# First-layer expert weights split by GpSimd during the stage before, into the memory of the attention output; first routing roots loaded in that stage

### What is the reference?

```python
def _L0_ffn_ref(hidden_states, gate_w, gate_bias, fc1_w, fc2_w, w1, w2, shared_up_w, shared_down_w):
    H, LAT, INTER, E, G, TOPK_G, TOP_K = (256, 128, 128, 32, 4, 2, 8)
    x = hidden_states.reshape(-1, H)
    logits = jnp.einsum('th,eh->te', x.astype(jnp.float32), gate_w)
    scores = jax.nn.sigmoid(logits)
    sb = scores + gate_bias
    grp = sb.reshape(T, G, E // G)
    group_scores = jax.lax.top_k(grp, 2)[0].sum(-1)
    _, gidx = jax.lax.top_k(group_scores, TOPK_G)
    gmask = jax.nn.one_hot(gidx, G, dtype=sb.dtype).sum(1)
    masked = jnp.where(gmask[:, :, None] > 0, grp, -jnp.inf).reshape(T, E)
    _, topi = jax.lax.top_k(masked, TOP_K)
    wsel = jnp.take_along_axis(scores, topi, axis=1)
    wsel = wsel / wsel.sum(-1, keepdims=True) * ROUTED_SCALE
    cw = jnp.zeros((T, E), jnp.float32).at[jnp.arange(T)[:, None], topi].add(wsel)
    x_lat = x @ fc1_w.T
    h = relu2(jnp.einsum('tl,eil->eti', x_lat, w1))
    h = h * cw.T[:, :, None]
    y_lat = jnp.einsum('eti,eli->tl', h, w2)
    routed = y_lat @ fc2_w.T
    shared = relu2(x @ shared_up_w.T) @ shared_down_w.T
    return (shared + routed).reshape(orig_shape)

x = x + _L0_attn_ref(_layernorm(x, axis=-1), ...)
x = x + _L0_ffn_ref(_layernorm(x, axis=-1), ...)
x = x + _L1_attn_ref(_layernorm(x, axis=-1), ...)
x = x + _L1_ffn_ref(_layernorm(x, axis=-1), ...)
```

### Which lines change?

- The split of `W1` moves into the front stage. SyncE loads its four parts of eight experts there, the third and fourth into the buffers that the first two leave, and GpSimd makes both halves of each part. They are written to the memory of `AO`, whose first half has been read by then; part q waits until chunk 4 + q of `AO` has been transposed. `AO` is freed after the experts stage, and `W1H` and `W1L` lie over it.
- Two parts of `W2` are loaded in the front stage in place of one; ScalarE splits their high parts at the start of the experts stage, as before. The last two are loaded and split in the experts stage, as before, but without `W1` beside them.
- The first quarter of the spread roots of chunk 0 is loaded in the front stage, after the store of the roots of chunk 5, into the raw buffers that `W1` has left. The experts stage loads 63 quarters.
- In the front stage the second chunk's split of `AO` is done before the first chunk's normalisation, the last chunk's routing is ordered differently among the residual sums on VectorE, and the last chunk's transposed roots get a bank of their own.

```diff
 NW = LAT + SHARED
 
 
-def front_phase(nc, a, AO, X, LH, LL, first_w, roots, ident, out, odd, rows):
+WG = 8
+
+
+def front_phase(nc, a, AO, X, LH, LL, w1, w2, wraw, fc2, W1H, W1L, roots, ident, out, odd, rows):
 
     E, G, N = EXPERTS, GROUPS_E, PER_GROUP
...
             sp.dma_start(down[:], a["L0_ffn_shared_down_w"].rearrange("(s p) n -> p s n", p=P)).then_inc(down_in, 16)
             sp.dma_start(bias_b[:, 0, :], a["L0_ffn_gate_bias"].rearrange("(o e) -> o e", o=1).to_broadcast([P, E]))\
                 .then_inc(bias_in, 16)
-            for to, source in first_w:
-                sp.dma_start(to, source).then_inc(first_in, 16)
+            for q in range(2):
+                sp.dma_start(wraw[:, q], w1[:, q * WG:(q + 1) * WG, :]).then_inc(w1_in[q], 16)
+            for q in range(2):
+                sp.dma_start(wraw[:, 2 + q], w2[:, q * WG:(q + 1) * WG, :]).then_inc(w2_in, 16)
+            sp.dma_start(fc2[:], a["L0_ffn_fc2_w"]).then_inc(w2_in, 16)
             sp.wait_ge(zeroed, 1)
             sp.dma_start(out[T:T + SPARE, :], zero[:, 0:D]).then_inc(cleared, 16)
             sp.dma_start(rows[T:T + SPARE, :], zero[:]).then_inc(cleared, 16)
...
                          blank.to_broadcast([SPARE, BLANKS, D])).then_inc(cleared, 16)
             sp.dma_start(odd[BLANKS * SPARE:T + SPARE, :], zero[0:T + SPARE - BLANKS * SPARE, 0:D])\
                 .then_inc(cleared, 16)
+            for q in range(2, NG):
+                sp.wait_ge(pool_wl, q - 1)
+                sp.dma_start(wraw[:, q % 2], w1[:, q * WG:(q + 1) * WG, :]).then_inc(w1_in[q % 2], 16)
             for c in range(CHUNKS):
+                if c == CHUNKS - 2:
+                    sp.wait_ge(pool_wl, NG)
+                    sp.wait_ge(stored0, 16)
+                    first = roots[0:QE, 0:CHUNK].rearrange("(o e) n -> o e n", o=1).to_broadcast([P, QE, CHUNK])
+                    sp.dma_start(wraw[:, 0:2].rearrange("p q e n -> p (q e n)").rearrange("p (e n) -> p e n", e=QE),
+                                 first).then_inc(sq_in, 16)
                 sp.wait_ge(act_ro, c + 1)
                 sp.dma_start(roots[:, c * CHUNK:(c + 1) * CHUNK], rootT[:, c % 2]).then_inc(stored[c % 2], 16)
-            sp.wait_ge(first_in, 16 * len(first_w))
+            sp.wait_ge(w2_in, 48)
+            sp.wait_ge(sq_in, 16)
             sp.wait_ge(cleared, 64)
             sp.wait_ge(stored0, 8 * CHUNKS)
             sp.wait_ge(stored1, 8 * CHUNKS)
...
             nc.gpsimd.tensor_tensor(GL[:], wg[:], GH[:].bitcast(F32), ALU.subtract).then_inc(gl_ready, 1)
             pool.wait_ge(wh_ready, 1)
             nc.gpsimd.tensor_tensor(WL[:], wu[:], WH[:].bitcast(F32), ALU.subtract).then_inc(wl_ready, 1)
+            for q in range(NG):
+
+                pool.wait_ge(w1_in[q % 2], 16 * (q // 2 + 1))
+                pool.wait_ge(pe_a, CHUNKS // 2 + q + 1)
+                part = slice(q * WG, (q + 1) * WG)
+                nc.gpsimd.tensor_scalar(W1H[:, part, :], wraw[:, q % 2], 1.0, None, ALU.mult).then_inc(pool_wh, 1)
+                pool.wait_ge(pool_wh, q + 1)
+                nc.gpsimd.tensor_tensor(W1L[:, part, :], wraw[:, q % 2], W1H[:, part, :].bitcast(F32), ALU.subtract)\
+                    .then_inc(pool_wl, 1)
 
         @block.tensor
...
             def root_columns(c, scored):
                 pe.wait_ge(roots_ready, c // 2 + 1)
                 pe.wait_ge(act_sc, scored)
-                if c >= 1:
-                    pe.wait_ge(act_ro, c)
+                if c == CHUNKS - 1:
+                    bank = TR[0:E, 0]
+                else:
+                    bank = RT[0:E]
+                    if c >= 1:
+                        pe.wait_ge(act_ro, c)
                 for j in range(TPC):
-                    ins = nc.tensor.transpose(RT[0:E, j * P:(j + 1) * P], root[:, c % 2 * TPC + j, :], ident[:])
+                    ins = nc.tensor.transpose(bank[:, j * P:(j + 1) * P], root[:, c % 2 * TPC + j, :], ident[:])
                 ins.then_inc(pe_ro, 1)
 
             for i in range(STEPS):
...
                 act.wait_ge(pe_ro, c + 1)
                 if c >= 2:
                     act.wait_ge(stored[c % 2], 16 * (c // 2))
-                nc.scalar.activation(rootT[:, c % 2], RT[0:E, :], ACT.Copy).then_inc(act_ro, 1)
+                bank = TR[0:E, 0] if c == CHUNKS - 1 else RT[0:E]
+                nc.scalar.activation(rootT[:, c % 2], bank, ACT.Copy).then_inc(act_ro, 1)
 
             act.wait_ge(wo_in, 16)
             nc.scalar.activation(WOH[:], wo[:], ACT.Copy).then_inc(woh_ready, 1)
...
                 rooting = i - 5 if i >= 5 and i % 2 else None
                 if at_f is not None:
                     score_copy(at_f)
-                if at_a is not None:
+                if at_a is not None and i != 1:
                     attended(at_a)
                 if i == 0:
...
...
                     sigmoids(at_n)
                 if rooting is not None:
                     root_copy(rooting + 1)
+                if i == 0:
+                    attended(1)
                 if at_a is not None:
                     normalise(at_a)
                     make_lines(at_a)
...
                 at_a, at_n, at_f = now(i, 0), now(i, 1), now(i, 2)
                 starts = (i - 3) // 2 if i >= 3 and i % 2 else None
                 ends = (i - 4) // 2 if i >= 4 and i % 2 == 0 else None
-                if at_a is not None:
+                if at_a is not None and i != 1:
                     attended_low(at_a)
                 if at_f is not None:
                     latent_low(at_f)
...
+                    attended_low(1)
                 if at_f is not None:
                     add_second(at_f, 0)
                 if starts is not None:
...
             latent_low(last)
             group_sums(b)
             refined_roots(b - 1)
-            add_second(last, 0)
             group_ranks()
             group_masks()
+            add_second(last, 0)
+            top_experts()
             add_second(last, 1)
-            top_experts()
+            shares(b)
             add_second(last, 2)
-            shares(b)
+            refined_roots(b)
             add_second(last, 3)
-            refined_roots(b)
-
-
...
         act_w, dve_wl, pool_wh, pool_wl = ph.sems("act_w dve_wl pool_wh pool_wl")
-        HIGH, LOW = (W1H, W2H), (W1L, W2L)
         HALF = WG // 2
-        LOWS = [(w, e) for q in range(1, E // WG) for w in range(2) for e in (q * WG, q * WG + HALF)]
+        LOWS = list(range(WG, E, HALF))
+        sq0 = wraw[:, 0:2].rearrange("p q e n -> p (q e n)").rearrange("p (e n) -> p e n", e=QE)
         sq_in = [ph.sem(f"sq_in{b}") for b in range(BUFS)]
         block = ph.block()
...
 
-            def load_weights(q, w):
-                sp.dma_start(wraw[:, q % 2, w], views[w][:, q * WG:(q + 1) * WG, :]).then_inc(raw_in[q % 2 * 2 + w], 16)
-
-            load(0, 0)
-            load_weights(1, 0)
-            load_weights(1, 1)
-            for q in range(1, BUFS):
-                load(0, q)
-            for w in range(2):
-                sp.wait_ge(dve_wl, w + 1)
-                load_weights(2, w)
-            for w in range(2):
-                sp.wait_ge(pool_wl, 2 * w + 2)
-                load_weights(3, w)
-            with sp.Fori(0, CHUNKS - 1) as g:
+            def load_weights(q):
+                sp.dma_start(wraw[:, 2 + q % 2], w2[:, q * WG:(q + 1) * WG, :]).then_inc(raw_in[q % 2], 16)
+
+            def after(g, q):
+                sp.wait_ge(dve_z, done(g * E + q * QE + QE - 1))
+                load(g + (q + BUFS) // NQ, (q + BUFS) % NQ)
+
+            load(0, 1)
+            load(0, 2)
+            sp.wait_ge(dve_wl, 1)
+            load_weights(2)
+            load(0, 3)
+            load(0, 4)
+            sp.wait_ge(pool_wl, 2)
+            load_weights(3)
+            for q in range(1, NQ):
+                after(0, q)
+            with sp.Fori(1, CHUNKS - 1) as g:
                 for q in range(NQ):
-                    sp.wait_ge(dve_z, done(g * E + q * QE + QE - 1))
-                    load(g + (q + BUFS) // NQ, (q + BUFS) % NQ)
+                    after(g, q)
             for q in range(NQ - BUFS):
                 sp.wait_ge(dve_z, done((CHUNKS - 1) * E + q * QE + QE - 1))
                 load(CHUNKS - 1, q + BUFS)
...
             nc.vector.memset(Y[:], 0.0).then_inc(y_set, 1)
-            for w in range(2):
-                dve.wait_ge(act_w, w + 1)
-                nc.vector.tensor_tensor(LOW[w][:, 0:WG, :], wraw[:, 0, w], HIGH[w][:, 0:WG, :].bitcast(F32),
-                                        ALU.subtract).then_inc(dve_wl, 1)
+            dve.wait_ge(act_w, 1)
+            nc.vector.tensor_tensor(W2L[:, 0:WG, :], wraw[:, 2], W2H[:, 0:WG, :].bitcast(F32), ALU.subtract)\
+                .then_inc(dve_wl, 1)
             give_credit(dve, dve_z, dve_hl, dve_x)
 
-            def weigh(g, e):
+            def weigh(g, e, spread):
                 n = g * E + e
-                if e % QE == 0:
```

(148 more changed lines are left out.)

2 lines of the change are left out of this document (1 added, 1 removed).

### What does the profiler show before the change?

One profiled execution on the slowest core, in us unless ns is written; L12 is line 12 of the kernel. 1 busy time (PEld: TensorE's weight loads), 2 busy tenths in 40 slices (PEclk: granted clock), 3 DMA queues, 4 the chain that ended last, 5 costly groups with the idle time before them and its releaser, 6 DMA issues. The chain is left out here.

```text
span 3123.2 us, 51426 instructions
## 1 busy us (share of the span) xinstructions
PE 2817.1 (90%) x17564; PEld 2237.4 (72%) x17564; DVE 1800.2 (58%) x3284; ACT 1463.9 (47%) x2689; POOL 792.0 (25%) x812
## 2 busy tenths in 40 slices
PE   5699999979779999599999999999999999978573
PEld 4534444458658777498888889888888988867452
DVE  5388888726667777645555555555555555556421
ACT  5337777766457777533333333333333333334110
POOL 2411221210052222122222222222222222214675
PEclk7879999989989999699999999999999999985566
DMA  4874655130078999100000000000000000002376
GB/s 143 237 104 70 84 75 71 24 93 3 8 185 169 182 175 171 39 1 10 10 10 10 10 2 8 10 10 10 10 10 10 0 10 10 8 27 86 87 171 125
DMA packets 183688, 193.65 MB, mean 62 GB/s; under 512 B 18256, under 2 KB 135536, under 8 KB 183024
## 3 DMA queue, kind: packets, MB, share of 16 engines
q1 hardware_dynamic: 175040, 177.10, 27.2%
q0 software_dynamic: 8544, 15.22, 2.8%
HBM read 149.89 MB, written 46.58 MB: 63 GB/s over the span
## 5 line engine op out<-in xcount | busy, mean ns | idle before, releaser
L744 DVE TENSOR_REDUCE score_pm<-score_SM 128x1 f32<-128x512 f32 (+3 forms) x608 | 364.3, 655 | 123.5 <-PE score_SM L613 73.9
L1718 POOL TENSOR_TENSOR lin_o2sum<-lin_o2sum,lin_o 128x512 f32<-128x512 f32 x128 | 165.8, 1296 | 1049.9 <-ACT lin_o L1754 1049.9
L1933 DVE SCALAR_TENSOR_TENSOR lin_go<-lin_gT,lin_O 128x512 f32<-128x512 f32 x128 | 88.0, 688 | 477.2 <-ACT lin_o L1754 477.2
L704 ACT ACTIVATE score_PR<-score_SE 128x512 f32<-128x512 f32 (+1 forms) x640 | 309.8, 557 | 104.9 <-PE score_SE L638 101.5
L1789 PE MATMUL lin_PJ<-C_XH,lin_WH 128*128 128x512 f32 x1032 | 343.0, 413 | 13.1 <-DVE lin_WL L1893 13.1
L1789 PE MATMUL lin_PJ<-C_XL,lin_WH 128*128 128x512 f32 x1032 | 322.8, 394 | 0.0
L1789 PE MATMUL lin_PJ<-C_XH,lin_WL 128*128 128x512 f32 x1032 | 321.3, 393 | 0.0
L1950 DVE TENSOR_TENSOR C_acc<-lin_OUT,C_acc 128x512 f32<-128x512 f32 x256 | 177.1, 692 | 141.9 <-PE lin_OUT L1824 139.6
L610 PE MATMUL score_SM<-score_KR,score_QR 96*128 96x512 bf16 (+3 forms) x768 | 229.8, 340 | 28.4 <-DMA score_V<-v_rows 26.0
L1737 ACT ACTIVATE lin_qT<-lin_PJ 128x512 f32<-128x512 f32 x129 | 76.9, 596 | 376.1 <-PE lin_PJ L1789 376.1
L1789 PEld LDWEIGHTS lin_PJ<-C_XH,lin_WL 128*128 128x128 f32 x1032 | 194.3, 188 | 45.1
(11 more groups left out here) (351 smaller groups left out, 6350.5 us busy)
## 6 DMA issues: line engine op xcount, KB each, us to landing
experts_sq<-B_roots SPq DMA_DIRECT2D x64, 1024.0 KB, 17.7
score_QR<-q_parts SPq DMA_DIRECT2D x96, 128.0 KB
score_KR<-k_parts SPq DMA_DIRECT2D x96, 128.0 KB
kept_GU<-L_ffn_gate_up_proj SPq DMA_DIRECT2D x48, 192.0 KB
v_rows<-qkv_vt SPq DMA_DIRECT2D x32, 256.0 KB, 2.6
score_V<-v_rows SPq DMA_DIRECT2D x16, 512.0 KB
C_w<-L_attn_w_qkv SPq DMA_DIRECT2D x51, 128.0 KB
q_parts<-qkv_parts SPq DMA_DIRECT2D x16, 384.0 KB
```

Of the source, the lines that this page charges most:

```text
L704: nc.scalar.activation(PR[:, st % BUFS, h, 0:width], SE[:, e % RING, 0:width], ACT.Exp, scale=SCALE)\
L744: nc.vector.tensor_reduce(pm[:, n % 2, h0:h0 + nh, t, k0 // CHUNK], SM[:, count % RING, 0:nh * nk].rearrange("p (h k) -> p h k", h=nh), AX ...
L1718: nc.gpsimd.tensor_tensor(o2sum[:, c], o2sum[:, c], o2[:], ALU.add).then_inc(pool_sum, 1)
```

### What were the times without the change?

| what | before |
|---|---|
| time, median of 3 | 3119.55 us |
| the profiled execution: its own time | 3125.01 us |
| the profiled execution: span of the trace | 3123.2 us |
| busy: PE, DVE, ACT, POOL | 2817.1, 1800.2, 1463.9, 792.0 us |
| loads of `experts_sq` from `B_roots` | 64 of 1024.0 KB, median 17.7 us from issue to landing |
| `experts_z` (L1417, DVE): busy; idle just before it | 171.0 us; 38.7 us, of which 31.9 us ended by the DMA of `experts_sq` |

### What did the forecast say?

The prediction took the full DMA queue, at 177 to 179 GB/s from 1000 us on, to limit the experts stage. Its terms, 18 + 4 + 2 - 1 = 23 us off, gave 3097 us, range 3088 to 3107.

### Did it help?

New time over old: 0.996, so close to no change.

The change makes the kernel faster, by a little more than half of what was forecast: 3107.39 us (median of 5 runs, 3105.55 to 3112.31) against 3120.62 us before (median of 5). The ratio is 0.996, with a 95% interval of 0.9949 to 0.997. Forecast were 3097 us, with a range that ended at 3107. The profiled execution took 3112.31 us and is the slowest of the five.

What follows compares the result with a forecast made beforehand.

Steps and rivals of the forecast that it cites:

- the price of GpSimd's splits in the front stage: Front stage: GpSimd's weight splits there may slow VectorE by about 1 us, counted as minus 1 us.
- the way to the other side: GpSimd's splits delay VectorE 1 us in each of 8 front-stage chunks, experts' start gain lost: 3127 us; slower had chance 0.03.
- The new order of the front stage: Front stage: its end comes about 4 us sooner, and its first step gains about 2 us from the earlier `AO` split.
- The gain of the experts stage: Experts stage: the DMA queue carries 3 MB less, which at 177 GB/s is 18 us.
- the early start: Start of the experts stage: work begins earlier, but is worth only what the DMA queue gains.
- the spread loads: Experts stage from 1000 us on: spread roots come more slowly than TensorE could use them, DMA share 1.0.
- TensorE alone: Start of the experts stage: gain read from TensorE only, 12 + 10.7 us and some slow-clock time, 25 to 30 us.
- the hole of 10.7 us: Start of the experts stage: TensorE's standstill of 10.7 us behind GpSimd, which splits weights and makes `hl`, should close.
- The first down product: Experts stage: it should come some 4 us behind the stage's start instead of 16.
- the account by bytes: Experts stage: an earlier start is worth what the DMA queue gains, 3 MB less at 177 GB/s, 18 us.

### Why the forecast had the direction right and the size wrong

The main cause of the measured outcome: the expected gains came nearly in full, and 7.5 us of them were lost in the front stage, where GpSimd's splits of the weights slow two of VectorE's operations that TensorE waits for. With two of the four splits moved to another step and nothing else changed the kernel took 3099.88 us instead of 3107.39 (8.6 us when each is set beside the kernel before that ran with it); the whole gap to the forecast of 3097 us was 10.4 us.

**The step that failed is the price of GpSimd's splits in the front stage.** The forecast put it at 1 us in all. It named the mechanism as the way to the other side (the splits hold VectorE up by 1 us in each of 8 chunks, where TensorE is fed by it), but as an unlikely case, and it left the clock out. The profile after the change shows two of VectorE's operations at 1.15 and 2.25 us instead of 0.43 and 0.41 beside a split, in each of two of the front stage's steps. VectorE's chain through the routing has no slack in these steps: TensorE waited 3.9 us for the roots instead of 1.4. After the wait the mean granted clock of 10 us was 0.68 (0.79 in the second place), where it had been 1.00, so part of it ran at 1.2 GHz, and the two steps took 4.9 and 4.7 us longer. That is 9.7 us in the profiled execution, the slowest of its kernel; the medians with the splits in and out of these steps differ by 7.5 us. With the splits in the other steps the front stage took 197.8 us, as long as with no splits in it at all (197.9 us), so it is not GpSimd's work that costs, but what it stands beside. The operations that TensorE waited for read two tensors of the on-chip memory; one between them with an input in PSUM, the memory that TensorE's products land in, kept its 0.68 us. One that reads a single tensor from the on-chip memory also rose, from 0.29 to 0.51 and 0.46 us, in steps that took no longer.

The Trainium skill's page "SBUF — State Buffer", section "Who interferes with whom", states that a VectorE instruction with two inputs in SBUF, the on-chip memory, contends with a GpSimd instruction that reads SBUF, since its second input comes through a read interface that both share, and that one with at most one SBUF input does not, outside the modes in which it uses two ports. The trace agrees, with 2.25 us beside a split against 0.41 before for the first kind and 0.68 against 0.68 us for the second; in which mode the one with a single input ran that rose to 0.51 us, the trace does not show. Read at the time, the rule would have said which of VectorE's operations to look at.

**The new order of the front stage, forecast at 4 us for the end and 2 us for the first step, was right.** The kernel before with the order alone took 3115.38 us instead of 3121.75, 6.4 us less; in its profile the front stage is 4.9 us shorter at its end and 1.8 us in its first step.

**The gain of the experts stage, forecast at 18 us, came somewhat smaller.** It is 16.6 us between the profiles before and after. The kernel with the moved splits is 15.5 us faster than the one with the new order alone (3099.88 against 3115.38 us), and as their front stages are equally long, this is the same gain between medians; between the profiles of these two it is 12.5 us.

**That not all of the early start would be kept was right, and that the spread loads set the pace of much of the stage too.** TensorE alone would have given 25 to 30 us by the forecast's count. With GpSimd's turns reordered so that TensorE waited 2.4 us for it instead of 9.5, the kernel was 14.9 us faster than before, against 13.2 us for the change as made, and not 8 to 10 us more. VectorE's wait for the spread loads was 40.7 us instead of 20.4, but that run was on another chip, and how much of the rise is the chip's is open. With half of the bytes of these loads the experts stage went from 399.9 to 381.8 us after the change and from 416.5 to 387.8 us before it, and the kernels to 3095.56 and 3099.24 us.

**That the hole of 10.7 us would close was wrong, without a price.** After the change TensorE still stood still behind GpSimd twice, for 6.3 and 3.2 us, since GpSimd's turn on the low part still stands behind a split that waits for the load of the second layer's weights (9.5 us at the longest). The forecast's sum had no term for the hole; it counted the DMA queue's bytes, and these came nearer to the measured gain (18 us against 15.5) than TensorE's 25 to 30. The first down product came 6.8 us behind the stage's start, not 4.

**What the account by bytes does not say is what the change is worth without the limit of the loads.** I expected more then, 22 to 28 us in the stage. With the loads halved in both kernels the change was worth 3.7 us in all and 6.0 us in the experts stage. The hole in the kernel before was a wait for the DMA queue as well (it shrank from 10.7 to 1.05 us), and the new place of the weights made TensorE's own pace slower by 0.75 us a chunk: with only the place changed the stage took 393.5 us instead of 387.8. Without that cost the rest of the change was worth 11.7 us there (393.5 against 381.8 us, on two chips), still less than with the full loads. So part of what the change gained came from the full DMA queue, and not in spite of it.

Open is how much that slower pace costs in the kernel as it is. Over eight chunks it would be 6 us if nothing else limited them, an estimate from 0.75 us a chunk; but most chunks wait for their loads, and no run has the full loads with the old placement and the rest of the change.

### What carries over to other kernels?

Idle GpSimd isn't free room: before work is moved there, look at which of VectorE's operations in the same stretch read two tensors of the on-chip memory, and whether TensorE waits for that chain; here the same splits cost 7.5 us in two steps and nothing measurable about one step later. Where a queue of loads is full, count an earlier start in bytes and not in closed gaps: here the bytes gave 18 us and the gaps 25 to 30, and 15.5 us were measured. And a wait of TensorE is to be priced with what its clock does after it: a wait that was 2.5 us longer cost 4.7 to 4.9 us.

### What did the runs show of the hardware that was not expected?

- The pace of a loop in which TensorE is never idle depends on where tensors lie in the on-chip memory. With halved loads 32 experts took 45.35 us with the high and low halves of `W1` where the kernel before has them, and 46.10 us, in two kernels, with them in the memory that the attention output had. With the same code otherwise the products of `LL` with `W1H` and of `hl` with `W2H` took 397 and 396 ns instead of 389. The tensors behind `W1` moved with it; which one matters, and why, is open.
- Two chips differ: the kernel before took 3121.75 us (median of 13) on one and 3130.3 us (median of 7) on the other.
